# Three full slots of one expert between the last two chunks of an AdaLN block with linear attention and a mixture of experts

### What does this kernel compute?

```python
mod = (silu(c) @ wmod).reshape(8, 6, 1, 1024)      # sa, ca, ga, sb, cb, gb
ga, gb = sign(ga) * max(|ga|, 0.25), sign(gb) * max(|gb|, 0.25)
h = layernorm(x) * (1 + ca) + sa
q, k, v = h @ Wq.T, h @ Wk.T, h @ Wv.T             # 4 heads, 256 / 256 / 512 wide
g = log_sigmoid(h @ Wgk1.T @ Wgk2.T + bgk2) / 32
# per head: S_t = diag(exp(g_t)) S_{t-1} + k_t v_t^T ; o_t = q_t^T S_t
o = o * rsqrt(mean(o*o) + 1e-5) * rms_w
x = x + ga * ((o * silu(h @ Wg.T)) @ Wout.T)
h = layernorm(x) * (1 + cb) + sb
gate = top-2 of softmax(h @ router_w.T), renormalised   # 8 experts
out = sum over e of gate[:, e] * (gelu(h @ w1[e]) @ w2[e])   # 1024 -> 2048 -> 1024
x = x + gb * out
```

### What does the change do?

A seventh expert, number 0, is cast too (84 pieces for 72). After the ranks of chunk 11 VectorE picks the expert with most rows so far; 1536 tokens with two experts each are 3072 rows over 8 experts, so it has at least 384, so its first three slots are full of rows of chunks 0 to 11. Its weights, the first of queue 0, are gathered by an index from the fp32 arrays, and its rows into three buffers of their own. The work of slots 0 to 2 is written in between the last steps of chunks 14 and 15, on TensorE, ScalarE and VectorE alike. The slot tables swap the picked expert with expert 0. Queue 1 begins with expert 7, or with 0 if 7 was picked; its last w1 piece and its w2 are loaded once the three row buffers and wo are free. The diff, cut to its core (in the tensor and last vector part the removed lines are left out; `slot_tables` is the table code of before with the swap):

```diff
-MIDDLE = (1, 6, 2, 5, 3, 4)
+MIDDLE = (0, 1, 6, 2, 5, 3, 4)
...
+ROWS = [n - NLEAD for n in range(NSLOT)]
+LOADS = [max(n - NLEAD + 2, 1) if q == 0 else n + 1 for q, n in SEQ]
...
                 def first_w1(q, js=range(4)):
                     for j in js:
-                        r0 = 7168 * q + j * 256
-                        g.dma_start(out=w1q[q][:, j * 4096:(j + 1) * 4096].rearrange("p (c n) -> p c n", c=2),
-                                    in_=w1_d[r0:r0 + 256, :].rearrange("(p c) n -> p c n", c=2)).then_inc(d_w1[q][j], 16)
+                        g.indirect_dma_start(
+                            out=w1q[q][:, j * 4096:(j + 1) * 4096], out_offset=None, in_=w1f_d,
+                            in_offset=bass.IndirectOffsetOnAxis(first_weights[:, 4 * q + j:4 * q + j + 1], 0),
...
-                    for n in range(n0, min(n1, 72)):
+                    for n in range(n0, min(n1, 84)):
...
-                precast(0, 6)
+                precast(0, 12)
...
-                        precast(6, 12)
-                    else:
-                        precast(6 * (i - 2), 6 * (i - 1))
+                    precast(12 + 7 * (i - 3) - max(i - 9, 0), 19 + 7 * (i - 3) - max(i - 8, 0))
                     if i == 14:
+                        g.wait_ge(v_star, 1)
                         g.wait_ge(t_k, 32)
                         first_w1(0)
                         g.wait_ge(t_v, 64)
                         first_w2(0, (0, 1))
...
-                scatter_rows(13)
-                first_w2(0, (2, 3))
-                scatter_rows(14)
-                scatter_rows(15)
...
+                g.wait_ge(t_g, 64)
+                g.wait_ge(d_sc[0], 32 * 6)
+                g.wait_ge(d_sc[1], 32 * 6)
+                for s in range(NLEAD):
+                    gather_first_rows(s)
+                first_w2(0, (2, 3))
+                scatter_rows(13)
+                first_w1(1, (0, 1))
+                scatter_rows(14)
+                scatter_rows(15)
+                first_w1(1, (2,))
                 g.wait_ge(d_sc[0], 32 * 8)
                 g.wait_ge(d_sc[1], 32 * 8)
-                gather_rows(0)
                 g.wait_ge(v_tab, 1)
-                gather_rows(1)
-                gather_rows(2)
-                g.wait_ge(t_g, 64)
-                first_w1(1, (0,))
                 gather_rows(3)
                 gather_rows(4)
-                next_w1(0)
-                first_w1(1, (1,))
+                g.wait_ge(t_T2, NLEAD)
+                g.wait_ge(v_meta, NLEAD)
+                first_w1(1, (3,))
+                g.wait_ge(t_out, 32)
...
+                slot_transposes(0)
                 pe.wait_ge(v_rk, 13)
                 rank(13, R[1], 0)
                 pe.wait_ge(v_og, 62)
+                pe.wait_ge(v_hT2, 1)
                 transposes(T, sg, 8).then_inc(t_Tog, 1)
+                pe.wait_ge(v_m, 30)
+                first_product(0, 0)
                 pe.wait_ge(v_og, 64)
                 pe.wait_ge(v_ogT, 31)
                 transposes(T, sg, 8, 8).then_inc(t_Tog, 1)
+                pe.wait_ge(v_rk, 14)
+                first_product(0, 1)
                 pe.wait_ge(v_ogT, 32)
                 pe.wait_ge(v_U, 8 * (NCH - 1))
+                out_half(0, SA)
+                slot_transposes(1)
                 out_half(1, SB)
+                pe.wait_ge(v_am, 16)
+                first_product(0, 2)
+                first_product(0, 3)
                 pe.wait_ge(v_xn2, 15)
+                pe.wait_ge(v_hT2, 2)
                 transposes(T, rowl[0], 8).then_inc(t_Th, 1)
+                hidden_transposes(0, 0)
+                first_product(1, 0)
                 pe.wait_ge(v_h2T, 15)
+                route(Tf[:, 0:8])
+                hidden_transposes(0, 1)
                 pe.wait_ge(v_dgb, 1)
+                pe.wait_ge(v_m, 32)
                 for hf in range(2):
                     pe.matmul(Y2[hf], onesf, gbs[:, hf * 512:(hf + 1) * 512],
                               start=True, stop=True).then_inc(t_gb, 1)
+                first_product(1, 1)
+                pe.wait_ge(v_lg, 15)
+                rank(14, Tf, 8)
+                first_product(1, 2)
+                pe.wait_ge(v_rk, 15)
+                slot_transposes(2)
+                first_product(1, 3)
+                pe.wait_ge(v_xn2, 16)
+                pe.wait_ge(v_hT2, 3)
+                transposes(T, rowl[1], 8).then_inc(t_Th, 1)
+                second_product(0, 0, 8)
+                pe.wait_ge(v_h2T, 16)
+                route(Tf[:, 0:8])
+                second_product(0, 8, 16)
+                first_product(2, 0)
+                hidden_transposes(1, 0)
+                pe.wait_ge(v_lg, 16)
+                rank(15, Tf, 8)
+                first_product(2, 1)
+                hidden_transposes(1, 1)
+                first_product(2, 2)
+                first_product(2, 3)
+                second_product(1, 0, 16)
+                hidden_transposes(2, 0)
+                hidden_transposes(2, 1)
+                second_product(2, 0, 8)
+                pe.wait_ge(v_rk, 16)
+                slot_transposes(3)
+                second_product(2, 8, 16)
+                first_product(3, 0)
+                first_product(3, 1)
+                slot_transposes(4)
+                first_product(3, 2)
+                first_product(3, 3)
+                for s in range(3, NSLOT):
...
+                act.preload_act_table_set("gelu_and_others")
+                for j in range(4):
+                    gelu(0, j)
+                act.preload_act_table_set("natural_log_exp_and_others")
                 rstd2(15)
                 gate_exp(14)
+                act.preload_act_table_set("gelu_and_others")
+                for j in range(4):
+                    gelu(1, j)
+                act.preload_act_table_set("natural_log_exp_and_others")
                 gate_exp(15)
-
                 act.preload_act_table_set("gelu_and_others")
-                for s in range(NSLOT):
+                for s in range(2, NSLOT):
...
+                def choose_first():
+                    cnt, top, e512 = mods[:, 0:8], mods[:, 8:16], mods[:, 25:26]
+                    e0, last, e2048 = mods[:, 24:25], mods[:, 26:27], mods[:, 27:28]
+                    chained(ve.tensor_tensor(out=cnt, in0=run, in1=eoff, op=ALU.subtract))
+                    chained(ve.max(out=top, in_=cnt))
+                    chained(ve.max_index(out=mxi, in_max=top, in_values=cnt))
+                    chained(ve.tensor_copy(out=e0, in_=mxi[:, 0:1]))
...
+                    if i == 13:
+                        choose_first()
...
                 mask_scores(15)
                 add_out(14, 0, R[0])
...
                 residual(14, 1)
                 gated(15, 2)
                 gated(15, 3)
+                ve.wait_ge(d_y[0], 64)
+                slot_columns(0)
                 evict_og(15, 0)
+                row_gates(13)
+                positions(13, R[1])
                 evict_og(15, 1)
                 stats2(14)
                 normalize2(14)
-                row_gates(13)
-                positions(13, R[1])
-                add_out(15, 0, R[0])
+                add_out(15, 0, SA)
                 residual(15, 0)
-                evict_h2(14)
-                logits(14, R[2])
+                slot_columns(1)
                 add_out(15, 1, SB)
                 residual(15, 1)
...
+                evict_h2(14)
                 ve.wait_ge(a_Sb, 8 * (NCH - 1))
                 clamp(modc[:, 40:48], modc[:, 40:48])
                 for k in range(8):
                     mm = ve.tensor_single_scalar(out=gbs[:, k * 128:(k + 1) * 128], in_=identf,
                                                  scalar=col(40, k), op=ALU.mult)
                 mm.then_inc(v_dgb, 1)
+                hidden(0, 0)
+                logits(14, Tf)
+                top2(14)
+                stats2(15)
+                hidden(0, 1)
+                row_gates(14)
+                positions(14, Tf[:, 8:24])
+                normalize2(15)
                 for hf in range(2):
                     ve.wait_ge(t_gb, hf + 1)
                     ve.tensor_copy(out=gbc[:, hf * 512:(hf + 1) * 512], in_=Y2[hf]).then_inc(v_gb, 1)
+                slot_columns(2)
+                for s in range(NLEAD):
+                    first_meta(s)
+                evict_h2(15)
+                logits(15, Tf)
+                top2(15)
                 ve.wait_ge(v_gb, 2)
+                weigh(0)
+                hidden(1, 0)
+                row_gates(15)
+                positions(15, Tf[:, 8:24])
+                hidden(1, 1)
+                slot_tables()
+                weigh(1)
+                hidden(2, 0)
+                hidden(2, 1)
+                ve.wait_ge(v_tab, 2)
+                slot_columns(3)
+                slot_meta(3)
+                weigh(2)
+                slot_columns(4)
+                slot_meta(4)
+                for s in range(3, NSLOT):
+                    hidden(s, 0)
```

(187 more changed lines are left out.)

269 lines of the change are left out of this document (109 added, 160 removed).

### What did one profiled run look like?

How to read it: one execution, slowest core, us unless ns; L and a number is a source line. 1 busy time by engine, 2 the same in 40 slices (tenths; PEclk the granted TensorE clock), 3 DMA queues, 4 the chain that set the end, 5 groups by cost and what they waited for, 6 DMA issues and landing times.

```text
span 1461.3 us, 23528 instructions; the slowest of 8 cores (1396.8 to 1461.3 us)
## 1 busy us (share of the span) xinstructions
PE 1265.3 (87%) x7554; PEld 614.9 (42%) x7554; DVE 670.7 (46%) x1744; ACT 435.0 (30%) x866; POOL 529.5 (36%) x566
## 2 busy tenths in 40 slices
PE   1688768999999999989952989988999999989996
PEld 1234334444444444444421444434454445434443
DVE  1232446766766666667655323423333333322331
ACT  1244522555555555545510111111111111101110
POOL 3000010112222222101212666576665666466651
PEclk9999898999999999999985999989999999989998
DMA  9998796898878878778597895886597439922842
GB/s 193 164 168 138 117 136 131 100 133 135 132 125 130 130 124 127 106 109 108 101 168 136 121 157 129 188 235 105 157 242 191 60 83 303 199 37 31 232 80 44
DMA packets 70518, 201.09 MB, mean 138 GB/s; under 512 B 40796, under 2 KB 41180, under 8 KB 57984
## 3 DMA queue, kind: packets, MB, share of 16 engines
q0 software_dynamic: 64640, 180.27, 70.1%
q1 hardware_dynamic: 5760, 19.31, 4.8%
HBM read 576.22 MB, written 76.09 MB: 446 GB/s over the span
## 4 chain that ended last, share of the span: by engine, by line
PE 69%; DMA 10%; DVE 9%; issue 7%; ACT 3%; POOL 1%; DVEq 1%; another core or an unknown queue 0%; ACTq 0%; POOLq 0%
PE R L1142 17%; PE R L626 15%; PE SB L1165 9%; PE SA L1165 9%; PE R L698 8%; PE T L590 4%; DMA mst<-wmod 3%; PE O L590 2%; DMA wo<-WoutT 2%; DMA y<-yb,sidx 2%; DVE U L1477 1%; DVE sg L1487 1%; PE O L642 1%; DMA wg<-w1b,widx 1%; DMA wo<-w2t 1%
## 5 line engine op out<-in xcount | busy, mean ns | idle before, releaser
L1433 ACT ACTIVATE he<-R 128x512 bf16<-128x512 f32 x156 | 91.1, 597 | 569.1 <-PE R L1142 301.1
L1142 PE MATMUL R<-wqk,hT 128*128 128x512 bf16 x672 | 164.7, 388 | 8.0 <-issue 4.6
L467 POOL DMA_INDIRECT xrows<-row,posi x28 | 28.3, 1010 | 363.6 <-DVE posi L1628 297.2
L1502 DVE TENSOR_SCALAR hT<-T,modc 128x128 bf16<-128x128 bf16 x424 | 111.7, 341 | 73.0 <-PE T L590 50.3
L1142 PE MATMUL R<-wg,hT 128*128 128x512 bf16 x576 | 140.2, 387 | 3.3 <-issue 1.7
L1992 DVE SCALAR_TENSOR_TENSOR yb<-SA,gate,gbc 128x512 f32<-128x512 f32 x39 | 29.3, 751 | 232.8 <-PE SB L1165 166.6
L1165 PE MATMUL SA<-wv,heT 128*128 128x512 bf16 x336 | 128.6, 383 | 5.6 <-issue 2.7
L1165 PE MATMUL SB<-wv,heT 128*128 128x512 bf16 x336 | 128.6, 383 | 2.8 <-issue 2.8
L698 PE MATMUL R<-wo,ogT 128*128 128x512 bf16 x496 | 122.6, 399 | 8.9 <-DMA wo<-WoutT 4.1
L1985 DVE COPY heT<-O 128x1024 bf16<-128x1024 bf16 x78 | 53.1, 690 | 144.4 <-remote 87.4
L1165 PE MATMUL SA<-wo,heT 128*128 128x512 bf16 x288 | 112.4, 390 | 5.6 <-DMA wo<-w2t 3.9
(11 more groups left out here) (316 smaller groups left out, 1948.6 us busy)
## 6 DMA issues: line engine op xcount, KB each, us to landing
w1b<-w1t POOLq DMA_DIRECT2D x48, 512.0 KB, 16.6
w2b<-w2m POOLq DMA_DIRECT2D x24, 512.0 KB, 25.6
xring<-x SPq DMA_DIRECT2D x18, 512.0 KB, 21.4
y<-xring SPq DMA_DIRECT2D x16, 512.0 KB, 4.2
mst<-wmod POOLq DMA_DIRECT2D x8, 768.0 KB, 9.4
mst<-wmod POOLq DMA_DIRECT2D x8, 512.0 KB, 25.5
wqk<-WqkT POOLq DMA_DIRECT2D x4, 1024.0 KB, 52.2
wv<-WvT POOLq DMA_DIRECT2D x4, 1024.0 KB, 75.7
```

The source lines that it names most:

```text
L1142: mm = pe.matmul(R[(4 * s + j) % 3], hT2[s % 2][:, k * 128:(k + 1) * 128], w1q[q][:, w0:w0 + 512], start=(k == 0), stop=(k == 7))
L1433: act.activation(out=he[s % 2][:, j * 512:(j + 1) * 512], in_=R[(4 * s + j) % 3], func=AF.Gelu).then_inc(a_he, 1)
L1502: mm = ve.tensor_scalar(out=dst[:, k * 128:(k + 1) * 128], in0=src[:, k * 128:(k + 1) * 128], scalar1=col(c_scale, k), scalar2=col(c_bias, ...
```

### How fast was the old version?

| | |
|---|---|
| time, median of 3 runs | 1451.36 us (1441.71 to 1483.31) |
| profiled execution: its time | 1462.84 us |
| its span, the slowest core (core 1) | 1461.3 us |
| spans of the eight cores | 1396.8 to 1461.3 us |
| PE busy / clock granted, core 1 | 1265.3 us (87%) / 0.953 |
| DVE / ACT / POOL busy | 670.7 / 435.0 / 529.5 us |
| chain that ended last | PE 69%, DMA 10%, DVE 9%, issue 7% |

### What happened to the run time?

The kernel now needs 4.2% more time.

The changed kernel took 1524.66 us (median of 4 runs, 1508.51 to 1543.88) against 1455.78 us for the kernel before. The ratio is 1.0415, with a 95% interval of 1.0251 to 1.0579: slower. The profiled execution took 1514.18 us; the slowest core is core 1 again, with 1512.6 us for 1461.3 us, and every core is 42 to 58 us longer.

What follows compares the result with a forecast made beforehand. The prediction took the kernel as bound by TensorE in chunks and slots, with a serial tail as the gap between. About 50 us to gain, less 20 for new waits and 2 for casts, left 28 off 1451: 1423 us, range 1400 to 1445.

Steps and rivals of the forecast that it cites:

- the price of the added casts: In the chunks: 12 more casts, 6 MB, were put at 2 us.
- the price of the new waits between the chunks: Between chunks and slots: full DMA engines, late weights and rows, and VectorE's added copies were put at 20 us of new waits.
- The 6 MB: In the chunks: the size of the 12 more casts, put at 2 us.
- That the three slots fill the gap: Between chunks and slots: three slots of 15.2 us, 45 us, would fill TensorE's 42.4 us idle; at most about 50 us gained.
- the slow clock: From 740 to 800 us the granted clock falls to 0.50; some 7 us of the possible gain was put on it.
- The late row gather: Slot 0's rows behind six weight pieces: chunk 15's tail back 40 us or more, with casts slowing the chunks: about 1462 us.
- The loads of queue 1: First weights of both queues: 16 pieces of 1 MB need 97 us at some 165 GB/s, the last landing about 817 us or later.

### Why was the prediction wrong?

The forecast was 1423 us, 28 us less than before, in a range of 1400 to 1445. The changed kernel came out 4% slower than the one before (ratio 1.0415), above the range. The step that failed first is the price of the added casts; the price of the new waits between the chunks failed as well.

Two times are used below: the rank of chunk 12 (TensorE's rank matmul of that chunk), with which the chunks' regular steps end, and the start of slot 5's transposes. Both are averages over the eight cores. Before the change the rank of chunk 12 came at 725 us and slot 5 began 127 us later; in the changed kernel it came at 760 us, and slot 5 began 142 us later.

**The main cause is the casts.** The change casts the weights of a seventh expert to bf16 during the chunks, 12 pieces more, to 84. The prediction put this at 2 us. That term was mis-sized by more than ten times: the kernel before with the changed kernel's casts alone measured 1.0249 times its time (1.0180 to 1.0318), and its chunks ended 34 us later, as they did in the changed kernel (35 us). With these casts taken out of the changed kernel, its chunks ended at 726 us.

The 6 MB were right (201 MB moved before, 207 after), and the DMA engines had room for them on average: they were about 0.82 busy in a step of 40 us with six casts. What they cost came mostly at the start.

The changed kernel asks for twelve casts ahead of the loop and seven more in its first step, nineteen for the twelve of before. On core 1 the store of y there took 42.5 us, the reload of x behind it 30.6 us, and TensorE stood 20.4 us for what follows it, with its clock granted at 0.67 and 0.60 in the 40 us around that wait. By the rank of chunk 1, 30 of the 35 us were lost. The eleven steps behind it, with the DMA engines 0.99 to 1.05 busy in the first of them (core 4, 330 to 570 us), lost 5 us together.

Twelve casts ahead of the loop and none in its first step cost nothing (1.0023, 0.9980 to 1.0066): one store took 35.5 us, but the reload came in 4.4. The same 84 casts with six ahead, six in the first step and then eight, eight and seven a step still ended the chunks 21 to 27 us late, as the two steps behind the eights took 46 and 47 us and the other steps lost some 10 us more. So the added casts are not free once the start is spared, but what the twelve would cost with at most seven in any step, or in the last steps, where the changed kernel's DMA engines were 0.70, 0.57 and 0.33 busy (core 4, 610 to 730 us), no run shows.

The Trainium skill says in "DMA: Bandwidth & Descriptors", section "Issuing engines are not separate DMA queues", that transfers of all issuing engines run on the same 16 DMA engines and interleave. The trace agrees: the stores of y come from SyncE's queue and the casts from GpSimd's, and the median store in the steps went from 3.5 us to 8.6 us (core 4, 290 to 570 us). The same page of the Trainium skill, in its section "Queues, rings and completion order", has each DMA engine take turns between queues packet by packet; our estimate from that, if the packets of both queues are alike, is that a store that alone takes 4 us is held up about twofold. The 8.6 us are near that, the 42.5 us behind the twelve casts ahead of the loop are not, and the measurement decides.

**That the three slots fill the gap** was right in its sizes and wrong as a step. A slot is 15.2 us long, from the first product of slot 2 to that of slot 3, so three slots are 45 us of work; the gap was some 50 us with the slow clock in it, and the prediction took 50 off and gave 20 back for new waits. With the casts taken out again, the changed kernel measured 1.0187 times the kernel before (1.0110 to 1.0264), and the stretch from the rank of chunk 12 to slot 5 took 146 us for 127. Had all 50 us been won it would have been 77, so what stood against the gain was not 20 but some 70 us, waits and slow clock together. Nor did the slow clock come back: in the changed kernel, core 1, the granted clock in that stretch was 0.81 for 0.82 before, and the same 506 matmuls were 93.2 us busy for 87.4. The gap was not free time: it was a serial chain (layernorm, router, ranks, tables, scatter, gather), and slot work that waited for its inputs held up the parts of the chain that stood behind it in an engine's order. Between the ranks of chunks 12 and 15 the cores took 77 us on average, for 44 before.

**The late row gather** was named as the way to the other side: if it moved the tail of chunk 15 back by 40 us or more, with the casts slowing the chunks as well, the time would be about 1462 us. It came. Slot 0's rows were asked for behind six weight pieces and landed 26.7 us after their issue; TensorE stood 21.1 us on the slowest core, with chunk 15's output product behind it. The ranks of chunk 15 came 68 us later than before, 35 of them from the chunks and 33 from this stretch. So the condition was met, and the price of about 11 us over the time before was far too low. With the slot's rows in a buffer of their own and gathered first, the stretch to slot 5 became only 6 us shorter, because slot 3's rows and VectorE's copies were waited for next.

**The loads of queue 1** were summed as bandwidth (16 pieces, 97 us) but not by their order. Its last w1 piece and its w2 were asked for after the slot tables, in front of slot 4's gathers, while the DMA engines had been 0.27 and 0.19 busy for 40 us just before. TensorE waited 13.7 us on the slowest core and 19.2 us on core 4. With the w2 asked for in that idle stretch, and the casts paced, the wait was 1.9 us and the stretch to slot 5 took 124 us for 142.

With casts paced, w2 early and rows first together, the kernel measured 1.0089 times the kernel before (1.0033 to 1.0146). Both queue faults were real, and the interleaving is then worth 9 us (118 for 127), less than its casts cost there (21 us). With both faults mended and no added casts the sum of these parts would be some 9 us faster than before; that is an estimate, and it was not run.

What stays open: the sum of the parts in the last stretch was not taken down to single waits, no run moved the tables or VectorE's copies, and no run placed the added casts better.

### What carries over to other kernels?

Background transfers are priced by the step and by what is already asked for when it begins, not by the average. Take the busy share of the DMA engines in one step and add what the step is to carry. Here a step at 0.82 took a seventh cast for about 1 us or less (5 us in eleven steps, 10 us in eight with the casts paced), though the store of y in it went from 3.5 to 8.6 us; nineteen casts by the end of the first step cost 30 us, and two steps behind eight casts each about 6 and 8 us. Look first at the transfers on the critical loop (a store, a reload, a scatter), and put the background work where the trace shows room. A gap in TensorE that is a serial chain through other engines isn't filled by putting work into the same in-order streams unless that work's inputs have landed; ask first which transfer each inserted instruction waits for and what stands ahead of it in the queue. After an insertion look for the stretch where the DMA engines have gone idle: what is asked for too late belongs there.

### What did the runs show that was not expected?

A store of 512 KB from SyncE's queue, 3.5 us in the median of the steps before, took 35.5 us and 42.5 us behind twelve casts on GpSimd's queue. One such late transfer is absorbed by the loop (ratio 1.0023), two in a row are not: with seven more casts in the next step the rank of chunk 1 moved from 287 to 319 us on core 1, and without them it stayed between 284 and 292 us on all cores. Past that, TensorE kept its pace almost whole though the DMA engines were 0.99 to 1.05 busy (core 4, 330 to 570 us): the eleven steps from the rank of chunk 1 to that of chunk 12 took 443 us, for 438 before.
